# VO loaded in quarters, expert rows cleared in pieces, gate products dealt over one step, fourth projection moved

### What is the reference?

```python
xn = layernorm(x)                               # x: 4 x 512 x 128, fp32
xq = einsum('btd,hrd->bthr', xn, Q)             # Q, K: 16 x 64 x 128
xk = einsum('bud,hrd->buhr', xn, K)
attn = softmax(einsum('bthr,buhr->bthu', xq, xk) / sqrt(128))
a = einsum('bthu,bud,hde->bte', attn, xn, VO)   # VO: 16 x 128 x 128
gates = softmax(tokens @ wg)                    # 2048 tokens, 8 experts
# a token goes to its best expert, if its place there is within 320
h = relu(dispatched @ w1 + b1)                  # w1: 8 x 128 x 512
y = combine(h @ w2 + b2)                        # w2: 8 x 512 x 128
out = x + a + y
```

### What was edited?

VO (`VOp`) and its first row spread over partitions (`vo0`) are loaded in four quarters of four heads each, the first behind the layouts of step -1, the others in quads 1 and 2; GpSimd subtracts each quarter by itself, the later ones between scatters. The extra column of `VOp` is set at the start. The expert rows are cleared by four DMAs, one behind each of steps 0 to 3. The loads of biases and of `w2` are issued later. The products for the gate, before a block between steps 0 and 1, stand at three places inside step 0. The one-hot choice is made after step 1, the prefix sum after step 2. The projection of head 3 is made right behind that of head 2. ScalarE's first Exp stands behind the eight normalising activations, not ahead of them.

```diff
@@ -164,7 +164,8 @@
 
 
         x_in = [sem(f"x_in{b}") for b in range(B)]
-        vo_in = sem("vo_in")
+        vo_in = [sem(f"vo_in{quarter}") for quarter in range(4)]
+        vo_pad_ok = sem("vo_pad_ok")
         wg_in = sem("wg_in")
         bias_in = sem("bias_in")
         const_step = sem("const_step")
@@ -274,8 +275,9 @@
             yield "logits"
             one(0, 1)
             yield "places"
-            for k in range(2, 4):
-                one(0, k)
+            one(0, 2)
+            yield "order"
+            one(0, 3)
             yield "weights"
             with eng.Fori(1, EXPERTS_AT) as quad:
                 for k in range(4):
@@ -297,6 +299,13 @@
 
         def lo_part(s):
             return p_hi[1][:, 2 + s.par, :] if isinstance(s.n, int) and s.n in (2, 3) else lo_made[s.par][:, :]
+
+        def projected(quad, k):
+
+            if isinstance(quad, int) and quad == 0 and k in (-2, -1):
+                return [Step(0, 2), Step(0, 3)] if k == -2 else []
+            s = Step(quad, k + 4)
+            return [s] if s.real() else []
 
         def laid_out(eng, quad, k, *sems):
 
@@ -424,30 +433,55 @@
                         load_w2(e + 1, 1 - q)
 
 
-            for k in range(-4, -2):
+            def load_vo(quarter):
+                heads = slice(quarter * (H // 4), (quarter + 1) * (H // 4))
+                sp.dma_start(VOp[:, heads, 0:D], VO[heads, :, :].rearrange("h d e -> d h e")).then_inc(vo_in[quarter], 16)
+
+            def load_vo_first(quarter):
+                heads = slice(quarter * (H // 4), (quarter + 1) * (H // 4))
+                sp.dma_start(vo0[:, heads, :], VO[heads, 0:1, :].rearrange("h o e -> o h e").to_broadcast([D, H // 4, D]))\
+                  .then_inc(vo_in[quarter], 16)
+
+            def clear_rows(quarter):
+                n = SLOTS // 4
+                sp.dma_start(rows_in[quarter * n:(quarter + 1) * n, :].rearrange("(p c) m -> p c m", p=P),
+                             zeros[:, :].unsqueeze(1).to_broadcast([P, n // P, D])).then_inc(zero_ok, 16)
+
+            def load_b2(half):
+                e = slice(half * (E // 2), (half + 1) * (E // 2))
+                sp.dma_start(b2_sb[:, e, :], b2[e, :].rearrange("(o e) m -> o e m", o=1).to_broadcast([P, E // 2, D]))\
+                  .then_inc(bias_in, 16)
+
+            for k in range(-4, 0):
                 one(0, k)
-            sp.dma_start(VOp[:, :, 0:D], VO.rearrange("h d e -> d h e")).then_inc(vo_in, 16)
-            sp.dma_start(vo0[:, :, :], VO[:, 0:1, :].rearrange("h o e -> o h e").to_broadcast([D, H, D])).then_inc(vo_in, 16)
-            for k in range(-2, 1):
-                one(0, k)
-
+            load_vo(0)
+            load_vo_first(0)
+            one(0, 0)
+            load_w1(0)
             sp.wait_ge(const_step, 1)
-            sp.dma_start(rows_in[0:SLOTS, :].rearrange("(p c) m -> p c m", p=P),
-                         zeros[:, :].unsqueeze(1).to_broadcast([P, SLOTS // P, D])).then_inc(zero_ok, 16)
+            clear_rows(0)
             one(0, 1)
+            clear_rows(1)
+            one(0, 2)
+            clear_rows(2)
+            one(0, 3)
+            clear_rows(3)
+            one(1, 0)
+            load_vo(1)
+            load_vo_first(1)
+            one(1, 1)
+            load_vo(2)
             sp.dma_start(b1_raw, b1.rearrange("e (n f) -> (e n) f", f=P)).then_inc(bias_in, 16)
-            sp.dma_start(b2_sb[:, :, :], b2.rearrange("(o e) m -> o e m", o=1).to_broadcast([P, E, D])).then_inc(bias_in, 16)
-            load_w1(0)
-            for q in range(2):
-                load_w2(q, q)
-            sp.wait_ge(w_ok, 4)
-            for k in range(2, 4):
-                one(0, k)
-            with sp.Fori(1, EXPERTS_AT - 1) as quad:
-                for k in range(4):
-                    one(quad, k)
+            one(1, 2)
+            load_vo_first(2)
+            one(1, 3)
+            load_vo(3)
             for k in range(2):
-                one(EXPERTS_AT - 1, k)
+                one(2, k)
+                load_b2(k) if k else load_vo_first(3)
+            load_b2(0)
+            load_w2(0, 0)
+            load_w2(1, 1)
             sp.wait_ge(scattered, 16 * TILES)
             for q in range(2):
                 load_rows(q, q)
@@ -505,6 +539,9 @@
                 pool.memset(k_1h[i][0:R, :].bitcast(fp32), 0.0).then_inc(pad_ok, 1)
             for i in range(2):
                 pool.memset(negmax[i][:, :, :].bitcast(fp32), 0.0).then_inc(pad_ok, 1)
+            pool.memset(VOp[:, :, D:D + 1], 0.0).then_inc(vo_pad_ok, 1)
+            pool.wait_ge(vo_pad_ok, 1)
+            pool.memset(VOp[0:1, :, D:D + 1], 1.0).then_inc(vo_pad_ok, 1)
             pool.wait_ge(pad_ok, 10)
             for i in range(4):
                 pool.memset(k_1h[i][0:1, :].bitcast(fp32), 1.0).then_inc(pad_ok, 1)
@@ -538,11 +575,12 @@
             pool.wait_ge(k_1h_in[1], 16)
             load_tokens(0)
 
-            pool.wait_ge(vo_in, 32)
-            pool.tensor_tensor(VOp[:, :, 0:D], VOp[:, :, 0:D], vo0[:, :, :], ALU.subtract).then_inc(vo_ok, 1)
-            pool.memset(VOp[:, :, D:D + 1], 0.0).then_inc(vo_ok, 1)
-            pool.wait_ge(vo_ok, 2)
-            pool.memset(VOp[0:1, :, D:D + 1], 1.0).then_inc(vo_ok, 1)
+            def take_first(quarter):
+                heads = slice(quarter * (H // 4), (quarter + 1) * (H // 4))
+                pool.wait_ge(vo_in[quarter], 32)
+                pool.tensor_tensor(VOp[:, heads, 0:D], VOp[:, heads, 0:D], vo0[:, heads, :], ALU.subtract).then_inc(vo_ok, 1)
+
+            take_first(0)
             count = [0]
 
             def link(ins):
@@ -589,12 +627,17 @@
             pool.tensor_copy(idx_in[:, :], r1[:, 0, :]).then_inc(idx_ok, 1)
             low_tokens(1, NT, TILES)
 
-            pool.wait_ge(zero_ok, 16)
+            pool.wait_ge(zero_ok, 64)
             pool.wait_ge(idx_ok, 3)
             for t in range(TILES):
+                if t == 4:
+                    take_first(1)
+                elif t == 10:
+                    take_first(2)
                 pool.indirect_dma_start(out=rows_in, out_offset=bass.IndirectOffsetOnAxis(ap=idx_in[:, t:t + 1], axis=0),
                                         in_=xn[:, t, :], in_offset=None).then_inc(scattered, 16)
 
+            take_first(3)
             with pool.Fori(0, E // 2) as i:
                 for q in range(2):
                     pool.wait_ge(w1_hi_ok, i * 2 + q + 1)
@@ -709,10 +752,10 @@
                     if not s1.at_least(4):
                         act.wait_ge(pad_ok, 14)
                     act.activation(q_ml[s1.slot][0:1, 0:T // 2], M[1][0:1, 0:T // 2], ACT.Copy).then_inc(shift_ok, 1)
-                if a4.real():
-                    act.wait_ge(proj_made, a4.n + 1)
+                for made in projected(quad, k):
+                    act.wait_ge(proj_made, made.n + 1)
                     laid_out(act, quad, k, *([(k_hl_in, 32), (k_1h_in, 16)] if k % 2 else [(q_hh_in, 32)]))
-                    act.activation(hi_part(a4), proj_bank(a4)[:, :], ACT.Copy).then_inc(hi_ok, 1)
+                    act.activation(hi_part(made), proj_bank(made)[:, :], ACT.Copy).then_inc(hi_ok, 1)
 
             for part in steps(act, one):
                 if part == "scales":
@@ -722,11 +765,11 @@
                     act.activation(wg_r[:, 0, :], wg_sb[:, :], ACT.Copy).then_inc(wg_hi_ok, 1)
                     root(1, NT, TILES)
 
-                    act.activation(unused[:, :], ln[:, 0, 0:1], ACT.Exp)
                     act.wait_ge(scale_ok, 1)
                     for t in range(NT, TILES - NT):
                         act.activation(xn[:, t, :], acc[:, t // NT, t % NT, :], ACT.Identity,
                                        bias=ln[:, 2, t:t + 1], scale=ln[:, 3, t:t + 1]).then_inc(xn_rest_ok, 1)
+                    act.activation(unused[:, :], ln[:, 0, 0:1], ACT.Exp)
                 elif part == "tokens":
                     for b in range(1, B):
                         high_tokens(b)
@@ -737,7 +780,7 @@
                                    xn[:, NT:TILES, :].rearrange("p (b n) d -> p b (n d)", n=NT), ACT.Copy).then_inc(xa_hi_ok, 1)
                 elif part == "weights":
                     weights_high(0, 0)
-                elif part == "places":
+                elif part == "order":
 
                     act.wait_ge(gate_in_ok, 1)
                     act.activation(r3[:, 1, :, :], r3[:, 0, :, :], ACT.Exp).then_inc(gate_exp_ok, 1)
@@ -896,10 +939,10 @@
                     dve.tensor_tensor(a, a, y_sb[:, :, :], ALU.add).then_inc(acc_ok, 1)
                 if s.real():
                     low_part(1)
-                if a4.real():
-                    dve.wait_ge(hi_ok, a4.n + 1)
+                for made in projected(quad, k):
+                    dve.wait_ge(hi_ok, made.n + 1)
                     laid_out(dve, quad, k, (k_hl_in, 32) if k % 2 else (q_ml_in, 16))
```

(91 more changed lines are left out.)

### Where does the old version spend its time?

One profiled execution on the slowest core, in us unless ns is written; L12 is line 12 of the kernel. 1 busy time (PEld: TensorE's weight loads), 2 busy tenths in 40 slices (PEclk: granted clock), 3 DMA queues, 4 the chain that ended last, 5 costly groups with the idle time before them and its releaser, 6 DMA issues.

```text
span 553.4 us, 11002 instructions
## 1 busy us (share of the span) xinstructions
PE 530.0 (96%) x2773; PEld 439.6 (79%) x2773; DVE 477.6 (86%) x837; ACT 408.2 (74%) x737; POOL 95.4 (17%) x114
## 2 busy tenths in 40 slices
PE   4678999999999999999999999999999999999997
PEld 3467888879888888888888888888888888888876
DVE  6778999996548999999999999999999999999994
ACT  3647888881217888888888888888888888888884
POOL 6334872002204843000000020000000110000000
PEclk9679999999999999999999999999999999999999
DMA  5897765554554665555555565555555655555510
GB/s 152 197 258 201 198 167 137 120 140 117 155 153 107 182 176 121 125 133 133 133 124 122 120 159 120 123 133 133 133 123 120 164 122 120 122 133 133 133 39 20
DMA packets 63302, 76.06 MB, mean 137 GB/s; under 512 B 8849, under 2 KB 36017, under 8 KB 63281
## 3 DMA queue, kind: packets, MB, share of 16 engines
q1 hardware_dynamic: 61616, 71.62, 54.4%
q0 software_dynamic: 1664, 4.20, 2.4%
HBM read 11.29 MB, written 4.72 MB: 29 GB/s over the span
## 4 chain that ended last, share of the span: by engine, by line
PE 93%; DVE 4%; DMA 1%; issue 1%; ACT 0%; SPq 0%; DVEq 0%; ACTq 0%
PE M L1049 11%; PE SC L1062 11%; PE OUT L1089 10%; PE SC L1063 10%; PE OUT L1090 10%; PE OUT L1091 10%; PE OUT L1122 10%; PE OUT L1153 3%; PE OUT L1154 3%; PE OUT L1155 3%; PE OUT L1219 2%; PE M L1219 2%; PE M L1138 1%; PE SC L1208 1%; DMA qk_raw<-in_L_attn_K 1%
## 5 line engine op out<-in xcount | busy, mean ns | idle before, releaser
L834 DVE TENSOR_REDUCE negmax<-M 128x1 fp32r<-128x512 f32 x256 | 170.2, 686 | 33.0 <-PE M L1049 29.4
L674 ACT ACTIVATE probs<-SC 128x1024 f32<-128x1024 f32 x128 | 133.2, 1041 | 73.0 <-PE SC L1063 73.0
L843 DVE TENSOR_TENSOR p_lo<-probs,p_hi 128x1024 fp32r<-128x1024 f32 x128 | 155.3, 1213 | 1.9 <-ACT p_hi L683 1.9
L683 ACT ACTIVATE p_hi<-SC 128x1024 fp32r<-128x1024 f32 x128 | 134.0, 1047 | 0.0
L1049 PE MATMUL M<-k_hl,q_hh 128*128 128x512 f32 x256 | 98.8, 428 | 7.7 <-DMA k_hl<-lo_made 3.7
L1062 PE MATMUL SC<-q_hh,k_hl 128*128 128x512 f32 x256 | 101.3, 396 | 0.1
L1063 PE MATMUL SC<-q_ml,k_1h 128*128 128x512 f32 x256 | 100.9, 394 | 0.0
L1090 PE MATMUL OUT<-p_hi,xa_cur 128*128 128x512 f32 x252 | 99.7, 396 | 0.0
L1089 PE MATMUL OUT<-p_hi,xa_cur 128*128 128x512 f32 x252 | 99.6, 395 | 0.0
L1091 PE MATMUL OUT<-p_lo,xa_cur 128*128 128x512 f32 x252 | 99.1, 393 | 0.0
L667 ACT ACTIVATE y_sb<-OUT,rden 128x128 f32<-128x128 f32 x248 | 78.0, 375 | 0.2
(11 more groups left out here) (175 smaller groups left out, 604.6 us busy)
## 6 DMA issues: line engine op xcount, KB each, us to landing
q_hh<-hi_made SPq DMA_DIRECT2D x124, 128.0 KB, 2.3
k_hl<-hi_made SPq DMA_DIRECT2D x62, 128.0 KB, 2.3
k_hl<-lo_made SPq DMA_DIRECT2D x62, 128.0 KB, 2.4
q_ml<-lo_made SPq DMA_DIRECT2D x62, 128.0 KB, 2.4
k_1h<-hi_made SPq DMA_DIRECT2D x62, 128.0 KB, 2.4
w_cur<-W SPq DMA_DIRECT2D x56, 128.0 KB, 2.0
w_cur<-in_L_ffn_w SPq DMA_DIRECT2D x16, 256.0 KB, 2.9
xa_cur<-xa POOLq DMA_DIRECT2D x8, 256.0 KB, 2.6
```

Of the source, the lines that this page charges most:

```text
L674: act.activation(probs[half][:, :], SC[half][:, :], ACT.Exp, scale=SCALE)
L683: act.activation(p_hi[s.par][:, half * 2:half * 2 + 2, :].rearrange("p n t -> p (n t)"), SC[half][:, :], ACT.Exp, scale=SCALE).then_inc(p_ ...
L834: dve.tensor_reduce(negmax[s1.par][:, j % 2, j // 2 * 32:j // 2 * 32 + 1], M[j % 2][:, :], AX.X, ALU.max, negate=True).then_inc(max_ok, 1)
L843: dve.tensor_tensor(lo, probs[half][:, :], hi.bitcast(fp32), ALU.subtract).then_inc(p_lo_ok, 1)
```

### How fast was the old version?

| what | value |
|---|---|
| median of three runs | 555.49 us (555.24 to 557.49) |
| the profiled execution, its own time | 555.25 us |
| its span in the trace | 553.4 us |
| PE busy | 530.0 us (96%) |
| DVE busy | 477.6 us (86%) |
| ACT busy | 408.2 us (74%) |
| row maxima (L834, DVE) | 256 of 686 ns |
| low part of probabilities (L843, DVE) | 128 of 1213 ns |
| idle of PE ahead of M (L1049) | 7.7 us |
| load of the first row of VO, spread over partitions, issue to landing | 13.7 us |
| clearing of the expert rows, issue to landing | 7.3 us |

### Faster or slower?

The kernel now needs 1.3% more time.

The changed kernel took 564.16 us (median of four runs, 563.15 to 564.47) against 556.49 us for the kernel before on the same chip. The ratio is 1.0133, with a 95% interval of 1.0116 to 1.0151: it is slower by about 7.7 us. The span of the profiled execution went from 553.4 to 562.7 us. That is 9.3 us and not 7.7, because the profiled executions lie at the ends: 555.25 us is the shortest time of the kernel before, and 564.47 us the longest of the changed one.

The account below looks back on a forecast made before the run. The prediction took TensorE as the bound from step 3 on, 7.33 us a step; 6 us gained before that, less 0.6 us for the prefix sum and 0.5 us for later subtractions, gave about 5 us less: 550.4 us, range 547.8 to 552.9.

Parts of the forecast that it names:

- the gain at the start "should reach the end undiminished": Ahead of the TensorE-bound part that begins at step 3: about 5 us less, expected to last to the kernel's end.
- the three later quarters: GpSimd's later VO subtractions, about 1 us each, meet VectorE work with 0.4 us slack a step; may give back 0.5 us.
- The rival: Loads in quads 1 and 2, clearing, delay layouts; TensorE waits 1 us or so in some eight steps: 558 us; slower 0.04.
- the way that was forecast: Ahead of step 3: head 2's layouts no longer queue behind VO's load; step 1 starts near 34 instead of 38.5 us.
- set the pace of steps 0 to 2: Steps 0 to 2: VectorE's work makes about 6.3 us a step, and the choice behind step 1 adds 2 us.
- the gate products: Before the change they filled most of 4.90 us; perhaps 1.5 us of them now falls into waits of step 0.
- the maxima of step 2: VectorE's work in step 2, expected to be reached near 43.5 instead of 49.5 us, 6 us earlier.

### Why was the prediction wrong?

The prediction was 550.4 us, 5 us faster; the measured time is 7.7 us slower. The main cause: TensorE stood still for 7.3 us at the VO product of head 4, in step 6, because the second quarter of VO wasn't there. SyncE issued its load of the spread first rows at 73.12 us, behind the layouts of step 4; it came in by 83.47 us, the subtraction took 1.17 us, and the product had been due at 77.6 us. With these two loads issued behind step 1 instead, the wait was 1.3 us and the kernel took 556.0 us. With the loads of the first rows reading as many bytes from distinct rows, each at its place in the change (which subtracts the wrong rows and only measures), the wait was 1.35 us and the kernel took 553.1 us. So two things had to meet: a load issued about 4.5 us ahead of its use, and one that takes 10.3 us there instead of 4.4.

- **The step that failed: the gain at the start "should reach the end undiminished".** The prediction let a step take 7.33 us from step 3 on, with TensorE as its only limit, and priced the three later quarters only by GpSimd's subtraction, about 1 us each against VectorE's slack, 0.5 us in all. It never set the issue time of a quarter beside its use, and so put the wait for its data at nothing. The kernel before had all of VO in by 36.3 us, so its trace showed no wait for it. SyncE's part of step 4 ends with the layouts of head 8, and these wait for VectorE's low part, made at 70.0 us, when TensorE was already in step 5. So "behind step 4" meant 72.5 us, and the product in step 6 was due 5.1 us later. The term left out measures 9.4 us in step 6 (7.3 us of wait, and 2.05 us behind it, in a stretch whose granted clock is 0.71) and 1.6 us in step 10, where a layout stood behind the fourth quarter's load.
- **The time of a quarter's load.** A quarter of the bytes was not a quarter of the time: the whole load of the first rows (16 rows, 1 MB) took 13.5 to 13.7 us, a quarter (4 rows, 256 KB) 7.7 to 9.0 us, and the one that mattered at most 10.35 us. With distinct rows a quarter took 3.4 to 4.4 us.
- **The rival had the right place, not the shape.** The prediction's strongest way to the other side named the loads moved into quads 1 and 2 and gave 558 us by eight waits of 1 us. What came was one wait of 7.3 us and one of 1.4 us, and 564 us.
- **The start gained, but not by the way that was forecast.** In the profiled executions step 1 starts at 36.5 instead of 38.5 us, not at 34, and step 3 at 54.0 instead of 56.3: 2.3 us. The load of K came 0.7 us later in this execution; counted from TensorE's first product the gain is 3.05 us. In the kernel with the second quarter's loads issued behind step 1, which is the same program up to 48 us, the same count gives 5.0 us. So one trace doesn't size this term. The granted clock from 35 to 40 us was 0.50 in the changed kernel and 0.66 in that one, which makes a part of the spread. What the prediction had wrong here is the engine: it let VectorE set the pace of steps 0 to 2, but from 30 to 40 us, in steps 0 and 1, TensorE was busy 9.90 of 10 us. Step 0 and the gate products behind it took 10.2 us before (26.3 to 36.5); with the products inside, step 0 takes 9.9 us (26.8 to 36.7), so 0.3 us of them was hidden and not 1.5. The gain at step 1 is above all the 2.00 us of idle time that went. VectorE reached the maxima of step 2 at 47.5, not 43.5 us.
- **No part gives the gain alone.** With VO loaded whole and all else changed, TensorE stood still for 4.5 us ahead of step 1 and step 3 started at 56.2; the kernel took 556.2 us. With only the quarters, put into the kernel before, step 3 started at 57.4 and the kernel took 563.3 us. Layouts behind VO and the gate's block stood beside each other: with either one left, step 1 started at 38.9 to 39.4 us. That the two are the only limits there was read from traces, and not tested part by part.
- **"Undiminished" holds where nothing new waits.** With distinct rows step 3 started 3.1 us earlier than before, 1.6 us went in step 6, and the span was 1.4 us shorter (3.4 us by the medians).

### What carries over to other kernels?

When a load is cut up and moved later, set for each piece the time at which its queue can issue it beside the time at which it is used, from the trace; a piece needs issue, landing and whatever works on it between the two. Don't scale a load's time with its bytes when the pieces read fewer distinct rows. Where two limits end at nearly the same time, a part that removes one shows nothing by itself.

### What did the runs show of the hardware?

A load that spreads four rows of HBM over 128 partitions was slow by its repeated reading: 256 KB from 4 rows took 7.7 to 9.0 us from issue to landing, as many bytes and pieces from 512 rows 3.4 to 4.4 us. The DMA engines were not full meanwhile: in the middle of the second quarter's load, from 76 to 81 us, their busy share was 0.55 and they moved 40 GB/s. What in the memory or the engines makes it so was not tested. It also held up what was issued behind it: layouts of 128 KB landed after 9.7 us instead of 3.9. The wait itself cost 2.05 us more than its length: the eight matmuls behind it took 2.08 instead of 1.05 us, in a stretch whose granted clock was 0.71 after 7.3 us without work.
